# Layers 1 and 2 of a GNN block: the matmuls alternate between the two halves of the output features

### What is the reference?

```python
aggr = segment_sum(edge_features, edge_index[1], num_segments=num_vertex)   # edge_index = (src, dst)
collected = concatenate([x, aggr], axis=-1)          # 50000 x 512
h = relu(collected @ W1 + b1)                        # 512 -> 256
h = relu(h @ W2 + b2)                                # 256 -> 256
x = layernorm(x + h @ W3 + b3)                       # 256 -> 256
```

### Which lines change?

In `layer` the loop over the two halves m moves inside the loop over the passes. Each pass (weight block and moving operand) is now done for m = 0 and m = 1 before the next one. The last pass of each half counts `done`, and the wait for the low part of the sums stands ahead of the seventh pass.

```diff
--- before.py
+++ after.py
@@ -921,18 +921,19 @@
 
                 N = lanes(step.c) * subs(step.c)
                 reached(pe, z_used, step.count())
-                for m in range(KD):
-                    passes = [(w[:, k, m * LANES:(m + 1) * LANES], v[:, k, 0:N])
-                              for name, v_hi, v_lo in operands
-                              for w, v in ((w_hi[name], v_hi), (w_lo[name], v_hi),
-                                           (w_hi[name], v_lo))
-                              for k in range(KD)]
-                    for n, (w, v) in enumerate(passes):
-                        if m == 0 and n == 3 * KD:
-                            reached(pe, aggr_split, (step - FIRST_EDGE).count(plus=1))
-                        last = nc.tensor.matmul(z[:, m, 0:N], w, v, start=n == 0,
-                                                stop=n == len(passes) - 1)
-                    last.then_inc(done, 1)
+                passes = [(w[:, k, :], v[:, k, 0:N])
+                          for name, v_hi, v_lo in operands
+                          for w, v in ((w_hi[name], v_hi), (w_lo[name], v_hi),
+                                       (w_hi[name], v_lo))
+                          for k in range(KD)]
+                for n, (w, v) in enumerate(passes):
+                    if n == 3 * KD:
+                        reached(pe, aggr_split, (step - FIRST_EDGE).count(plus=1))
+                    for m in range(KD):
+                        product = nc.tensor.matmul(z[:, m, 0:N], w[:, m * LANES:(m + 1) * LANES], v,
+                                                   start=n == 0, stop=n == len(passes) - 1)
+                        if n == len(passes) - 1:
+                            product.then_inc(done, 1)
 
             def transpose_aggr(step):
                 f = step - FIRST_EDGE
```

### What did one profiled run look like?

One profiled execution on the slowest core, in us unless ns is written; L12 is line 12 of the kernel. 1 busy time (PEld: TensorE's weight loads), 2 busy tenths in 40 slices (PEclk: granted clock), 3 DMA queues, 4 the chain that ended last, 5 costly groups with the idle time before them and its releaser, 6 DMA issues.

```text
span 1309.1 us, 25878 instructions
## 1 busy us (share of the span) xinstructions
PE 1273.5 (97%) x7662; PEld 1122.4 (86%) x7662; DVE 1162.1 (89%) x2552; ACT 980.3 (75%) x1703; POOL 512.5 (39%) x525
## 2 busy tenths in 40 slices
PE   6999999999999999999999999999999999999992
PEld 5888888888888888888888888888898888888882
DVE  4998888888888999999999999999988888888884
ACT  5878787878788878887888788878866656565652
POOL 0000000000000555655556556555422767666764
PEclk9999999999999999999999999999999999999997
DMA  8567766776664577687786776875634444444521
GB/s 298 168 243 254 282 239 242 247 281 241 242 213 177 169 219 234 203 240 213 208 253 203 218 239 197 240 216 162 199 99 154 120 123 138 132 139 133 143 81 55
DMA packets 94421, 257.12 MB, mean 196 GB/s; under 512 B 17190, under 2 KB 31136, under 8 KB 81996
## 3 DMA queue, kind: packets, MB, share of 16 engines
q1 hardware_dynamic: 63552, 207.69, 45.3%
q0 software_dynamic: 30816, 48.78, 16.8%
HBM read 116.85 MB, written 142.03 MB: 198 GB/s over the span
## 4 chain that ended last, share of the span: by engine, by line
PE 97%; DVE 1%; issue 1%; ACT 1%; POOL 0%; DMA 0%; ACTq 0%; POOLq 0%; DVEq 0%
PE z L933 57%; PE z L974 27%; PE xT L901 10%; PE xT L988 3%; POOL out_dram L566 0%; DMA xin<-in_x_dram 0%; DVE y L866 0%; DVE h_lo L679 0%; ACT h_hi L596 0%; DVE stats L871 0%; ACT x_hi L588 0%; ACT z L598 0%; DVE x_lo L671 0%; DVE mean_var L880 0%; ACT std L626 0%
## 5 line engine op out<-in xcount | busy, mean ns | idle before, releaser
L596 ACT ACTIVATE h_hi<-z,bias 128x512 fp32r<-128x512 f32 (+1 forms) x492 | 339.5, 690 | 198.2 <-PE z L933 191.2
L598 ACT ACTIVATE z<-z,bias 128x512 f32<-128x512 f32 (+1 forms) x492 | 324.3, 659 | 0.0
L679 DVE TENSOR_TENSOR h_lo<-z,h_hi 128x1024 fp32r<-128x1024 f32 (+1 forms) x246 | 296.8, 1207 | 3.6 <-ACT z L598 3.6
L671 DVE TENSOR_TENSOR x_lo<-xT,x_hi 128x1024 fp32r<-128x1024 f32 (+1 forms) x122 | 148.4, 1216 | 72.3 <-ACT x_hi L588 70.6
L524 POOL DMA_INDIRECT aggr_table<-sums,add_at x98 | 167.0, 1704 | 112.0 <-DMA aggr_table<-sums,add_at 70.3
L974 PE MATMUL z<-hi_w,h_hi 128*128 128x256 f32 (+1 forms) x980 | 198.7, 283 | 2.1 <-DVE y L866 2.1
L974 PE MATMUL z<-hi_w,h_lo 128*128 128x256 f32 (+1 forms) x980 | 196.5, 281 | 0.0
L974 PE MATMUL z<-lo_w,h_hi 128*128 128x256 f32 (+1 forms) x980 | 196.5, 282 | 0.0
L651 ACT ACTIVATE y<-y,minus_mean,rstd 128x256 f32<-128x256 f32 (+1 forms) x344 | 182.9, 595 | 1.9 <-DVE minus_mean L815 1.9
L871 DVE BATCH_NORM_STATS2 stats<-y 128x6 f32<-128x256 f32 (+1 forms) x490 | 172.2, 414 | 6.1
L974 PEld LDWEIGHTS z<-hi_w,h_hi 128*128 128x128 f32 (+1 forms) x980 | 159.0, 189 | 12.2 <-issue 2.2
(11 more groups left out here) (87 smaller groups left out, 2056.1 us busy)
## 6 DMA issues: line engine op xcount, KB each, us to landing
aggr_table<-zeros SPq DMA_DIRECT2D x40, 1280.0 KB, 9.8
out_dram<-y SPq DMA_DIRECT2D x48, 1024.0 KB, 4.0
xin<-in_x_dram SPq DMA_DIRECT2D x47, 1024.0 KB
dst_add<-in_dst_dram SPq DMA_DIRECT2D x50, 256.0 KB, 4.3
e_in<-in_edge_attr_dram SPq DMA_DIRECT2D x24, 512.0 KB, 5.1
x_edge<-xg SPq DMA_DIRECT2D x24, 512.0 KB, 5.9
xin<-x_edge SPq DMA_DIRECT2D x24, 512.0 KB, 5.0
xg<-in_x_dram,x_from POOLq DMA_INDIRECT x98
```

The source lines that it names most:

```text
L596: nc.scalar.activation(hi[:, step.slot(2), m, 0:N], z[:, m, 0:N], ACT.Relu, bias=bias[:, m:m + 1]).then_inc(high_done, 1)
L598: nc.scalar.activation(z[:, m, 0:N], z[:, m, 0:N], ACT.Relu, bias=bias[:, m:m + 1]).then_inc(relu_done, 1)
L671: nc.vector.tensor_tensor(lo[:, :, 0:N], xT[:, :, 0:N], hi[:, :, 0:N].bitcast(FP32), ALU.subtract).then_inc(x_split, 1)
L679: nc.vector.tensor_tensor(lo[:, step.slot(2), :, 0:N], kept[:, :, 0:N], hi[:, step.slot(2), :, 0:N].bitcast(FP32), ALU.subtract).then_inc( ...
```

### What were the times without the change?

| what | value |
|---|---|
| time, median of 3 runs (lowest to highest) | 1310.94 us (1308.52 to 1311.26) |
| profiled execution: its own time, its span | 1310.86 us, 1309.1 us |
| busy, TensorE matmul / weight load | 1273.5 us (97%) / 1122.4 us (86%) |
| busy, VectorE / ScalarE / GpSimd | 1162.1 (89%) / 980.3 (75%) / 512.5 us (39%) |
| mean ns of a layer 1 or 2 matmul of 512 columns (L933) | 393 to 415 |
| mean ns of a layer 3 matmul of 256 columns (L974) | 281 to 283 |

### What was predicted before the run?

The prediction took TensorE, 97% of the chain that ended last, to bound the kernel. Losses of 24 us (pair slots), 11 us (edge slots) and perhaps 1 us (start and end) sum to 36 us: 1346 us, range 1324 to 1357.

### Faster or slower?

New time over old: 1.0275, so slower.

The changed kernel took 1346.51 us (median of 5 runs, 1345.07 to 1346.87) against 1310.46 us for the kernel before beside it: a ratio of 1.0275, with a 95% interval of 1.0263 to 1.0286. The profiled execution spans 1344.7 us, 35.6 us more than before.

What follows compares the result with a forecast made beforehand.

Steps and rivals of the forecast that it cites:

- TensorE gains nothing from reading an operand twice in a row: Layers 1 and 2: same matmuls and weight loads, no gain; opposite case 3% off, some 22 us, faster given 0.06.
- Plain slots make up for the late half: Plain slots: ScalarE and VectorE make up for the later first half before TensorE needs anything of theirs; no loss.
- Slots that sum edges wait about 0.5 us for the masks, 24 us in all: Pair slots: relu and the masks behind it come later, 0.5 us of new TensorE wait in 49 slots, 24 us.
- now both come at the end of the layer: Layer 1 in pair slots: relu must wait for the layer's last matmul, so starts some 0.74 us later.
- what lies between the last mask and TensorE at its full rate: Pair slots: masks end near 712.14; release and weight load precede the first matmul, within the 0.5 us wait.
- Edge slots lose 0.45 us each, 11 us in all: 24 edge slots: two more activations, about 1.2 us, ahead of x_hi delay x_lo and the transposes of the sums.
- Start and end lose perhaps 1 us: Start and end of the pipeline: a loss of perhaps 1 us together.

### Why was the prediction right, and which steps of it missed?

The main cause is that the first half of layer 1's output is finished nearly half a layer later than before: by the last matmul but one of the layer, and no longer by the middle one. ScalarE can't begin relu on it while TensorE computes the other half, and what follows in a line (x_hi, x_lo, h1_lo, then the masks in the slots that sum edges, or the transposes of the sums in the edge slots) reaches TensorE after it has run out of other work. The kernel went from 1310.5 to 1346.5 us. With the old order of matmuls, but both halves counted done at the layer's end, it took 1364.7 us; with the new order and that same count 1364.2 us. So the order of the products by itself costs and brings nothing; when the first half is handed over decides.

**TensorE gains nothing from reading an operand twice in a row: held.** In plain slots, where TensorE waits for nobody, a slot took 9.34 us in both kernels. Here is a plain slot's layer 1, first before (six groups of two, 401.89 to the transposes at 404.69), then after (three groups of four):

```profile
401.89 0.63 PE L933 MATMUL z<-x_hi,hi_w1x 128*128 128x512 f32 x2
...
404.69 1.03 PE L901 MATMUL xT<-identity,xin 128*128 128x128 f32 x8
```

```profile
404.35 1.08 PE L933 MATMUL z<-x_hi,hi_w1x 128*128 128x512 f32 x4
405.27 1.10 PE L933 MATMUL z<-x_hi,lo_w1x 128*128 128x512 f32 x4
406.21 1.09 PE L933 MATMUL z<-x_lo,hi_w1x 128*128 128x512 f32 x4
407.14 1.03 PE L901 MATMUL xT<-identity,xin 128*128 128x128 f32 x8
407.17 0.69 ACT L596 ACTIVATE h_hi<-z,bias 128x512 fp32r<-128x512 f32 x1 [1.71 <-PE z L933]
```

Twelve matmuls took 2.80 and 2.79 us, 0.233 us each. The Trainium skill, in "TensorE: Matmul & The Clock Gate", section "Wait — 56ns, not 53.3ns?", gives the start-to-start time of successive matmuls at the 2.4 GHz clock by their number of columns, 215.7 ns for 512. The trace does not agree on the size: its 233 ns, in either order, is 8% longer, and that is the figure that holds here.

**Plain slots make up for the late half: held**, with 9.34 us before and after.

**Slots that sum edges wait about 0.5 us for the masks, 24 us in all: held in size.** They lost 0.47 us each, 23.3 us. With the masks moved ahead of x_lo on VectorE, and nothing else changed, these slots were back at 10.06 us and the kernel took 1323.5 us. Two steps inside this sum missed and cancelled, which is luck. The first is "now both come at the end of the layer": the first half is finished one matmul before the second, so relu starts 0.52 us later against the layer's end (from 0.55 us ahead of the transposes to 0.03 us ahead), and not 0.74 us. (The half itself is 1.2 us later, five matmuls; but before, ScalarE was still at the norms when it was done.) The second is what lies between the last mask and TensorE at its full rate, for which the prediction left some 0.12 us: it was 0.33 us, 0.23 us to the first matmul and 0.10 us more to the second. With 0.36 us in hand before, 0.52 and 0.33 us make the 0.49 us of the trace. Had both halves come at the very end, as the prediction says, these slots would have lost more: the two kernels that count both halves by the layer's last matmul lost 0.69 us in each of them and took 1364 us, 18 us above the forecast.

**Edge slots lose 0.45 us each, 11 us in all: mechanism right, size a little off.** They lost 0.38 us each, 9.0 us in 24 slots: the transposes of the sums wait for x_lo, which comes later with relu. Again the one matmul counts: with both halves counted at the very end it was 0.60 us. With the old order in the edge steps, and the masks moved, the edge slots took 13.02 us (12.99 before) and the kernel 1313.8 us.

**Start and end lose perhaps 1 us: the term that was mis-sized.** They lost 3.2 us, 2.3 at the start (up to the fourth transposes of x) and 0.9 at the end. There the pipeline is not full and TensorE has nothing to put between layer 1 and what waits for it. Its waits for h1_lo grew by 2.7 us, from 3.7 to 6.4 us in all: at the start from 2.68 to 3.60 and from 1.07 to 1.84 us, and at the end there is a new one of 0.99 us. The one at the end is due to the late halves of layer 2: with the change in layer 2 alone it was there as well (0.97 us), and the end was as long as in the changed kernel. The start's loss also holds differences of TensorE's granted clock, and those are not clear of what differs from one execution to the next, as told below. By the slots, 23.3, 9.0 and 3.2 us and 0.2 in the plain slots make up the 35.6 us of the two spans, but for rounding.

Not tried was a kernel that keeps the new order and mends the start as well.

### What carries over to other kernels?

When a loop is reordered on the engine that is the bottleneck, look first at when each piece of its output is finished, not at its own time: the same matmuls at the same rate cost 2.75% more because the first half of the result came nearly half a layer later. Close the loop over all engines with timeline rows (here 6.75 + 0.23 + 3.59 us) and set it against the engine's own work in a slot (10.07 us); where it is longer, what sets the slot is that loop, even if every engine has idle time. A move in the order of work on an engine off the bottleneck can then give it back: the masks ahead of x_lo alone brought the kernel from 1346.5 to 1323.5 us.

### What did the runs show of the hardware that was not expected?

At the start TensorE was granted a lower clock for a part of the time, in the changed kernel's execution for more of it than in that of the kernel before. These are the windows of layer 1 in the third slot, first before, then after (columns: stretch, its length, busy us and instructions of PE, PEld, DVE, ACT and POOL, granted TensorE clock, DMA share, GB/s):

```profile
28.20:31.00 2.80, 2.80 (x12) 2.29 (x13) 2.36 (x2) 1.27 (x3) 0.00 (x0) 1.00 1.05 409
```

```profile
29.10:33.30 4.20, 4.20 (x12) 3.23 (x13) 2.36 (x2) 0.40 (x2) 0.00 (x0) 0.64 0.87 338
```

Before, TensorE had waited 1.07 us ahead of this layer and ran it at a granted clock of 1.00, the 2.4 GHz level; after, it had waited 1.84 us, and the granted clock was 0.64 on average, part of the layer at 1.2 GHz. The same twelve matmuls took 1.4 us more. That the longer waits brought this about is not shown, as one execution of each kernel was profiled. From 16 to 36 us the mean granted clock was 0.91 before, 0.83 in the changed kernel and 0.74 in the two kernels that count both halves by layer 1's last matmul. But with the change in layer 2 alone, where TensorE's waits at the start were those of before (2.7 and 1.07 us), it was 1.00, and the fourth transposes stood at 29.17 us, where before they stood at 31.09. So the start can differ by 1.9 us without any longer wait, nearly as much as the 2.3 us that it lost. In the slots that sum edges the waits of some 0.4 us went with nothing of the kind: the granted clock was 1.00 from 460 to 900 us.

The view of waits showed 9.8 us for the masks, where the slots lost 23.3 us: the modelled tails of pipelined matmuls hide a part of each short wait, and 41 waits were listed for 49 slots. Starts of slots, read from the timeline, give the true loss.
